# Attention block and quantised feed-forward on 8 cores: first feed-forward groups placed in the last four attention chunks, weights loaded piece by piece

## What was changed

- The 30 slots that have no projections (four chunks of six slots, and six behind them) each get one of the first 30 hidden-layer groups of tile 0, in the same three PSUM banks as the projections; the GELU of each follows on ScalarE. Pass 2 begins with the last two groups of the tile.
- `WfcT` and `WpjT` are four tensors each, laid over pass 1's buffers so that each piece can be loaded as soon as what it lies on is done: `WfcT` from slot 372 on, `WpjT` from slot 384 on. The transposed tile 0 is fetched at slot 378.
- In tile 0 the output is computed piece by piece of `WpjT`, for all four groups of rows at once, two of them in other PSUM banks.
- The bf16 copy `x1b` is no longer written from SBUF for every chunk; a DMA from DRAM to DRAM makes it for a whole tile, for tile 0 in pass 1 and for the others in pass 2.
- The search for the maximum lies in slots 24 to 168 instead of 16 to 131, the rounding in 174 to 370 instead of 137 to 382. GpSimd rounds one job ahead, and VectorE adds the low-rank part one slot later.
- The load of `ktm` is issued in slot 1 of a chunk instead of slot 0, that of `x` in slot 2 instead of 1, and the transpose of `ap` in slot 5 of its own chunk instead of slot 0 of the next; the square root and the reciprocal of the first layer norm come later in the chunk.

```diff
...
     NSLOT = NT1 * NG
-    W0 = 16
-    WS = W0 + (NSLOT - W0) * 5 // 16
+    W0 = 24
+    WS = W0 + (NSLOT - W0) * 2 // 5
...
     slot_wmax = [W0 + j * (WS - W0) // NJ for j in range(NJ)]
-    slot_half = [QS0 + i * (NSLOT - 2 - QS0) // (2 * NJ) for i in range(2 * NJ)]
+    slot_half = [QS0 + i * (NSLOT - 14 - QS0) // (2 * NJ) for i in range(2 * NJ)]
...
+    def rounded_at(n):
...
+        first = [0] if n == QS0 else []
+        return first + [i // 2 + 1 for i in half_at(n) if i % 2 == 0 and i // 2 + 1 < NJ]
...
             ring_uses.append(("q", n))
+        else:
+            ring_uses.append(("f", n - NSLOT))
...
             ring_uses.append(("l", i))
+    NFILL = NG + NS * (NCH + 1) - NSLOT
...
     d_kT, d_oT = sems("d_kT", 2), sems("d_oT", 2)
-    d_wf, d_wp, d_bp, d_x1T = sems("d_wf", 4), sems("d_wp", 4), sem("d_bp"), sem("d_x1T")
+    d_wf, d_wp, d_bp, d_x1T, d_xb = (sems("d_wf", 4), sems("d_wp", 4), sem("d_bp"),
+                                     sem("d_x1T"), sems("d_xb", 2))
...
     sb2 = lambda name, shape, dt: s2.enter_context(nc.sbuf_tensor(name, shape, dt))
-    WfcT = sb2("WfcT", [128, 8 * FF], BF16)
+    WfcT = [sb2(f"WfcT{i}", [128, 8 * 1024], BF16) for i in range(4)]
...
     x1_fm = sb2("x1_fm", [128, 8 * T1], BF16)
-    WpjT = sb2("WpjT", [128, 32 * D], BF16)
+    WpjT = [sb2(f"WpjT{i}", [128, 8 * D], BF16) for i in range(4)]
...
     R2 = lambda k, gr: rows2[:, 4 * k + gr % 4:4 * k + gr % 4 + 1]
-    pF = [s2.enter_context(nc.psum_tensor(f"pF{i}", [128, 512], F32)) for i in range(4)]
+    pFF = [s2.enter_context(nc.psum_tensor(f"pF{i}", [128, 1024], F32)) for i in range(2)]
+    pF = lambda n: pFF[n % 4 // 2][:, n % 2 * 512:n % 2 * 512 + 512]
...
                 e.wait_ge(a_qe, i + 1)
+            elif kind == "f":
+                e.wait_ge(a_g, i + 1)
...
         for i in range(4):
-            e.wait_ge(d_x1[i], 8 * NCH)
+            e.wait_ge(d_x1[i], 4 * NCH)
...
             for s in range(NS):
-                if s == 0:
-                    if c + 1 < NCH:
-                        sp_kT(e, c + 1)
-                    if c > 0:
-                        sp_oT(e, c - 1)
-                if s == 1:
+                n = NG + NS * c + s
+                if s == 1 and c + 1 < NCH:
+                    sp_kT(e, c + 1)
+                if s == 2:
                     sp_x(e, c)
-                sp_jobs(e, NG + NS * c + s)
-        e.wait_ge(p_o, NCH)
-        sp_x1T(e, 0)
-        sp_oT(e, NCH - 1)
+                if s == 5:
+                    sp_oT(e, c)
+                if n == NSLOT - 6:
...
+                    e.wait_ge(v_ring, 2 * NJ + NB)
+                    for i in range(2):
+                        e.wait_ge(d_qs[i], 8 * NJ)
+                    sp_x1T(e, 0)
+                if n == NSLOT:
+                    load_wpj(e, 0)
+                if c == NCH - 1 and s == 4:
+                    e.wait_ge(p_o, NCH)
+                    load_wpj(e, 1)
+                sp_jobs(e, n)
+        load_wpj(e, 2)
+        e.wait_ge(p_wo, 2 * NCH)
+        load_wpj(e, 3)
...
         e.dma_start(out=bpb[:], in_=bproj_d.broadcast_to([128, D])).then_inc(d_bp, 16)
-        for gr in range(2):
-            sp_xr(e, gr)
-        for b in range(4):
-            e.dma_start(
-                out=WpjT[:].rearrange("p (c f) -> p c f", f=D)[:, b * 8:b * 8 + 8, :],
-                in_=wpq_d[b * 1024:b * 1024 + 1024, :]
-                .rearrange("(c p) f -> c p f", p=128).transpose([1, 0, 2])).then_inc(d_wp[b], 16)
-        for gr in range(2, NCH):
+        for gr in range(NCH):
...
             e.wait_ge(d_y[i], 4 * NCH)
+    def load_wpj(e, b):
+        e.dma_start(
+            out=WpjT[b][:].rearrange("p (c f) -> p c f", f=D),
+            in_=wpq_d[b * 1024:b * 1024 + 1024, :]
+            .rearrange("(c p) f -> c p f", p=128).transpose([1, 0, 2])).then_inc(d_wp[b], 16)
...
     def sp_jobs(e, n):
-        if n >= NSLOT:
-            return
...
                 sp_ring(e, NJ + i + NRING)
-        for i in half_at(n):
+        for i in half_at(n - 1):
...
         if c >= 4:
-            e.wait_ge(d_x1[c % 4], 32 * (c // 4))
+            e.wait_ge(d_x1[c % 4], 16 * (c // 4))
...
             e.wait_ge(p_h1, NFC * t)
+        e.wait_ge(d_xb[t % 2], 16 * (t // 2 + 1))
...
                     pool_xf(e, c // CPT + 2)
-                if s == 0 and c == NCH - CPT:
-                    load_wfc(e)
+                if n == NSLOT - 12:
+                    e.wait_ge(p_qkv, NSLOT - 16)
+                    for i in range(4):
+                        e.wait_ge(d_x1[i], 16)
+                    pool_xb(e, 0)
+                    load_wfc(e, 0)
+                if n == NSLOT - 6:
+                    e.wait_ge(p_qkv, NSLOT - 8)
+                    load_wfc(e, 1)
+                if n == NSLOT:
+                    e.wait_ge(p_qkv, NSLOT)
+                    load_wfc(e, 2)
+                    load_wfc(e, 3)
...
                     pool_state(e, c)
-                if s == 3 and c >= 2:
+                if s == 5 and c >= 2:
...
                 e.wait_ge(d_bp, 16)
+            if gr % CPT == 0 and gr // CPT + 1 < NT1:
+                pool_xb(e, gr // CPT + 1)
...
                     .transpose([1, 0, 2])).then_inc(d_xf[t % 2], 16)
-    def load_wfc(e):
...
-        e.wait_ge(p_qkv, NSLOT)
-        for i in range(2):
-            e.wait_ge(d_qs[i], 8 * NJ)
-        for qq in range(4):
-            e.dma_start(
-                out=WfcT[:].rearrange("p (c f) -> p c f", f=FF)[:, :, qq * 1024:qq * 1024 + 1024],
-                in_=wfq_d[:, qq * 1024:qq * 1024 + 1024]
-                .rearrange("(c p) f -> c p f", p=128).transpose([1, 0, 2])).then_inc(d_wf[qq], 16)
+    def load_wfc(e, qq):
...
+        if qq == 0:
+            for i in range(2):
+                e.wait_ge(d_qs[i], 4 * NJ)
+        e.dma_start(
+            out=WfcT[qq][:].rearrange("p (c f) -> p c f", f=1024),
+            in_=wfq_d[:, qq * 1024:qq * 1024 + 1024]
+            .rearrange("(c p) f -> c p f", p=128).transpose([1, 0, 2])).then_inc(d_wf[qq], 16)
...
+    def pool_xb(e, t):
...
+        e.dma_start(out=x1b_d[t * T1:(t + 1) * T1, :], in_=x1s_d[t * T1:(t + 1) * T1, :]
+                    ).then_inc(d_xb[t % 2], 16)
     def pool_jobs(e, n):
-        for i in half_at(n):
-            if i % 2 == 0:
-                j = i // 2
-                r = NJ + NB + j
-                m = weight_rows(j)[2]
-                if j == 0:
-                    e.wait_ge(v_gm, 4)
-                e.wait_ge(d_ring[r % NRING], 16 * (r // NRING + 1))
-                w = wst[r % NRING]
-                e.tensor_scalar(w[:], w[:], sim[:, m:m + 1], MAGIC, OP.mult, OP.add
-                                ).then_inc(g_t1, 1)
+        for j in rounded_at(n):
+            r = NJ + NB + j
+            m = weight_rows(j)[2]
+            if j == 0:
+                e.wait_ge(v_gm, 4)
+            e.wait_ge(d_ring[r % NRING], 16 * (r // NRING + 1))
+            w = wst[r % NRING]
+            e.tensor_scalar(w[:], w[:], sim[:, m:m + 1], MAGIC, OP.mult, OP.add
+                            ).then_inc(g_t1, 1)
...
         e.dma_start(out=x1s_d[c * 128:(c + 1) * 128, :], in_=xr1[c % 4][:]
-                    ).then_inc(d_x1[c % 4], 16)
-        e.dma_start(out=x1b_d[c * 128:(c + 1) * 128, :], in_=xr1[c % 4][:]
...
                     pe_qkv(e, n)
+                else:
+                    pe_h(e, n - NSLOT, wait_bank(e, ("f", n - NSLOT))[:])
...
         for t in range(NT1):
-            e.wait_ge(d_x1T, 16 * (t + 1))
-            for fc in range(NFC):
+            for fc in range(NFILL if t == 0 else 0, NFC):
                 n = NFC * t + fc
-                if t == 0 and fc % 8 == 0:
-                    e.wait_ge(d_wf[fc // 8], 16)
+                if t == 1 and fc < 4:
+                    e.wait_ge(v_r2, fc // 2 + 1)
...
                     e.wait_ge(a_g, n - 3)
-                for dc in range(8):
-                    mm = e.matmul(pF[n % 4][:],
-                                  WfcT[:, dc * FF + fc * 128:dc * FF + fc * 128 + 128],
-                                  x1_fm[:, dc * T1:(dc + 1) * T1],
-                                  start=(dc == 0), stop=(dc == 7))
-                mm.then_inc(p_h1, 1)
+                pe_h(e, n, pF(n))
             if t == 0:
-                pass1_done(e)
-                e.wait_ge(v_r1, 2 * NCH)
+                pe_y_first(e)
+                continue
...
                 gr = CPT * t + ic
-                if gr >= 2:
-                    e.wait_ge(v_r2, gr - 1)
+                e.wait_ge(v_r2, gr - 1)
...
                     for fc in range(NFC):
-                        if gr == 0 and hf == 0 and fc % 8 == 0:
-                            e.wait_ge(d_wp[fc // 8], 16)
...
                                       h_sb[:, fc * T1 + ic * 128:fc * T1 + ic * 128 + 128],
-                                      WpjT[:, fc * D + hf * 512:fc * D + hf * 512 + 512],
```

(91 more changed lines are left out.)

## The program it belongs to

```python
def layer(x):                                   # x: (8, 8192, 1024) f32
    x = layernorm(x + attn(x))                  # chunked linear attention, 8 heads of 128
    return layernorm(x + ffn(x))

def attn(x):
    q, k, v = x @ Wq.T, x @ Wk.T, x @ Wv.T      # per head
    o = causal_linear_attention(q, k, v)        # state += k^T v; out = q state + mask(q k^T) v
    denom = max(|sum(q * cumsum(k))|, 1)
    return (rmsnorm(o / denom) * norm_w) @ Wo.T

def fake_quant_weight(w):                       # symmetric, per tensor, 8 bits
    scale = max(|w|) / 127
    return clip(round(w / scale), -128, 127) * scale

def ffn(x):                                     # 1024 -> 4096 -> 1024
    h = x @ fake_quant(W_fc).T + b_fc + 2 * (x @ A_fc.T) @ B_fc.T
    h = gelu(h)
    return h @ fake_quant(W_proj).T + b_proj + 2 * (h @ A_proj.T) @ B_proj.T
```

## Baseline

| what | value |
|---|---|
| time, median of 3 runs | 3114.92 us (3105.65 to 3126.05) |
| time of the profiled execution | 3108.49 us |
| its span, slowest core (core 7) | 3107.0 us |
| spans of all cores | 3086.7 to 3107.0 us |
| mean granted TensorE clock, all cores | 0.971 to 0.977 |
| TensorE busy | 2894.8 us (93%) |
| VectorE, ScalarE, GpSimd busy | 905.1, 916.9, 504.8 us |
| DMA traffic | 331.06 MB, mean 107 GB/s |

### One profiled run, no edit

The page is one execution under the profiler, slowest core; times in us unless marked ns, Lnnn a source line. Parts: engine busy times, 40 slices in busy tenths (PEclk is TensorE's granted clock), DMA queues, the critical chain, the costliest instruction groups (busy, mean ns, idle before and its releaser), DMA issues.

```text
span 3107.0 us, 40994 instructions; the slowest of 8 cores (3086.7 to 3107.0 us)
## 1 busy us (share of the span) xinstructions
PE 2894.8 (93%) x14470; PEld 1339.5 (43%) x14470; DVE 905.1 (29%) x1872; ACT 916.9 (30%) x1569; POOL 504.8 (16%) x482
## 2 busy tenths in 40 slices
PE   5789999988989898399999999999999999999998
PEld 2344444443444344244444444444444444444443
DVE  1567765555555465401100100110010010011001
ACT  1233333332333233133233223223323322322331
POOL 1112222222222222201100110110110011011001
PEclk9899999999999999799999999999999999999999
DMA  9998997976877775951210210121121021012101
GB/s 149 172 206 221 221 188 174 184 153 156 171 177 167 162 181 140 227 173 41 68 41 28 68 55 21 61 68 28 41 68 41 28 68 55 29 53 68 35 34 41
DMA packets 307318, 331.06 MB, mean 107 GB/s; under 512 B 210368, under 2 KB 235200, under 8 KB 307104
## 3 DMA queue, kind: packets, MB, share of 16 engines
q1 hardware_dynamic: 252336, 210.82, 28.1%
q0 software_dynamic: 54784, 117.62, 16.5%
HBM read 202.72 MB, written 100.66 MB: 98 GB/s over the span
## 4 chain that ended last, share of the span: by engine, by line
PE 83%; DMA 7%; DVE 3%; issue 3%; SPq 2%; POOL 1%; DVEq 0%; ACT 0%; POOLq 0%; ACTq 0%
PE pP L586 28%; PE pF L568 28%; PE pR L453 10%; PE pR L509 6%; PE pR L458 5%; DMA o2f<-ap 5%; SPq L310 1%; PE pR L536 1%; DMA wst<-wfcT 1%; DMA WqT<-wqT 1%; PE pA L494 1%; PE pA L497 1%; PE pS L485 1%; DVE xr L672 1%; DVE qo L741 1%
## 5 line engine op out<-in xcount | busy, mean ns | idle before, releaser
L586 PE MATMUL pP<-WpjT,h_sb 128*128 128x512 bf16 x4096 | 886.7, 379 | 0.0
L568 PE MATMUL pF<-x_fm,WfcT 128*128 128x512 bf16 x4096 | 886.7, 379 | 0.0
L586 PEld LDWEIGHTS pP<-WpjT,h_sb 128*128 128x128 bf16 x4096 | 400.8, 98 | 483.3
L568 PEld LDWEIGHTS pF<-x_fm,WfcT 128*128 128x128 bf16 x4096 | 400.8, 98 | 483.3
L915 ACT ACTIVATE h_sb<-pF,bfc_sb,svm 128x512 bf16<-128x512 f32 x512 | 395.9, 777 | 436.8 <-PE pF L568 436.6
L509 PE MATMUL pR<-WoT,o2f 128*128 128x512 bf16 x1024 | 273.1, 416 | 132.1 <-DMA o2f<-ap 76.8
L436 POOL DMA_DIRECT2D y<-xr x64 | 36.6, 572 | 1568.8 <-DVE xr L765 1556.8
L453 PE MATMUL pR<-x_fm,WqT 128*128 128x512 bf16 x1024 | 252.1, 396 | 42.2 <-DMA WqT<-wqT 34.0
L752 DVE SCALAR_TENSOR_TENSOR xr<-pP,svm,xr 128x1024 f32<-128x1024 f32 x64 | 82.2, 1284 | 666.1 <-PE pP L586 666.1
L458 PE MATMUL pR<-WvT,x_fm 128*128 128x512 bf16 x1024 | 242.9, 385 | 3.2 <-DMA WvT<-wvT 2.1
L880 ACT ACTIVATE junk<-xr 128x1024 bf16<-128x1024 f32 x64 | 67.6, 1056 | 601.6 <-DVE xr L752 601.6
(11 more groups left out here) (82 smaller groups left out, 1755.4 us busy)
## 6 DMA issues: line engine op xcount, KB each, us to landing
wst<-wfcT SPq DMA_DIRECT2D x64, 512.0 KB, 6.7
xr<-x SPq DMA_DIRECT2D x64, 512.0 KB, 5.5
x1s<-xr POOLq DMA_DIRECT2D x64, 512.0 KB, 3.7
wst<-wprojT SPq DMA_DIRECT2D x64, 512.0 KB, 5.0
xr<-x1s SPq DMA_DIRECT2D x64, 512.0 KB, 3.8
y<-xr POOLq DMA_DIRECT2D x64, 512.0 KB, 3.0
x_fm<-xT POOLq DMA_DIRECT2D x16, 1024.0 KB, 17.1
x1b<-xr POOLq DMA_DIRECT2D x64, 256.0 KB, 5.3
```

The costliest lines, as they stand in the source:

```text
L568: mm = e.matmul(pF[n % 4][:], WfcT[:, dc * FF + fc * 128:dc * FF + fc * 128 + 128], x1_fm[:, dc * T1:(dc + 1) * T1], start=(dc == 0), stop ...
L586: mm = e.matmul(pP[gr % 2][:, hf * 512:hf * 512 + 512], h_sb[:, fc * T1 + ic * 128:fc * T1 + ic * 128 + 128], WpjT[:, fc * D + hf * 512:fc ...
```

## On the chip

Faster: a run takes 4.5% less time than it did.

The changed kernel takes 0.9545 of the time of before (95% interval 0.9461 to 0.9629), so it is 4.5% faster. The profiled execution took 2968.75 us (span 2967.2 us on core 2) against 3108.49 us. The ratio leaves out executions in the slow state, in which a die runs at a lower granted clock: of the changed kernel two of four (3016.17 and 3515.75 us, against 2968.75 and 2979.11), of the kernel before one of four (3531.02 us).

The account below looks back on a forecast made before the run. The prediction took TensorE to bound pass 2, and attacked the stretch before it, where TensorE was busy for only 32.1 of 79.3 us. It summed 3114.9 - 36 - 12 = 3067 us, range 3035 to 3097.

Parts of the forecast that it names:

- 36 us for moving the first feed-forward groups into the end of pass 1: Last projection through tile 0's hidden layer: about 95 us plus 3.5 for the last two groups, 98.5 against 134.6.
- 12 us for all else: Rest of pass 1: 12 us saved net, from TensorE's waits on the residual add (55.4 us) and transposed output (37.5).
- Pass 2 is bound by TensorE and the change leaves all tiles but the first as they are: Pass 2: each tile takes 55.25 us for the hidden layer and 55.25 for the output, without a gap.
- the 51.8 of 30 groups: Pass 2, tile 0: 30 of 32 hidden-layer groups, 1.73 us each, leave for the end of pass 1.
- The stretch behind the last projection grows from 79 to about 95 us: Between last projection and pass 2: 80 us of TensorE work plus 15 us allowed for waits, instead of 79.3 us.
- WpjT in four pieces costs nothing: Tile 0's output: the last WpjT piece is needed about 41 us after the output starts, so no cost.
- The clock was counted only behind the last projection: Between last projection and pass 2: granted clock 0.72; TensorE's 32.1 us busy there become some 28 at full clock.
- Denser rounding and the loads would cost something: Rest of pass 1: denser rounding, and x1's first transpose and WfcT loads in chunks 58 and 59, reduce the 12 us.
- The strongest way to the other side: Last chunks: each Wo waits some 20 us; chunks 25 to 59 slow by 1 us each; the 36 are lost, 3125 us.

## Review

### Why the prediction was wrong

The forecast of 3067 us summed two gains, 36 us for moving the first feed-forward groups into the end of pass 1 and 12 us for all else. The first was about the right size on six of the eight cores; the second was far too small.

**Main cause of the measured outcome.** Most of the gain has nothing to do with the feed-forward groups. It comes from VectorE adding the low-rank part of the quantised weights one slot later. The 33 chunks 25 to 58 took 659.5 us and take 576.2, 83 of the 140 us by which the slowest core's span fell. Before, VectorE's program had that add ahead of the residual add of the first half of `Wo`, and the matmul it adds comes behind `Wo` on TensorE. So VectorE idled for TensorE, and then TensorE idled, 47.5 us in 18 waits, for the PSUM bank that VectorE hadn't emptied yet. With this move alone the kernel before took 0.975 of its time (the whole change: 0.9545), that stretch took 571 to 587 us and the waits were gone. With it undone in the changed kernel, the stretch went back to 625 to 632 us. Late rounding by GpSimd made the longest of the waits longer: with the rounding one job ahead alone the stretch took 618 to 632 us, still with 18 waits for the residual add, but none over 2.0 us.

Point by point:

- *Pass 2 is bound by TensorE and the change leaves all tiles but the first as they are.* Right: from the last `Wo` to the end it went from 1781.3 to 1736.7 us. The 44.6 us are the 51.8 of 30 groups less some 7, of which 3.8 are a wait of TensorE for the last GELU (on every core), which the sum had left out.
- *The stretch behind the last projection grows from 79 to about 95 us.* It grew from 81.3 to 88.9 on core 7, 104.1 on the slowest core of the profile and 116.6 on core 0. Net saving with pass 2's part: 37, 22 and 9 us against 36 forecast. The mechanism is right: on core 7 TensorE was busy for 80.9 us, against 80 in the sum, and idle for 8, against 15. The size is that of six of the eight cores (80 to 89 us). On core 0 TensorE waited 33.7 us in one piece for the transpose of tile 0, which took 52.1 us from issue to landing, against 26.6 on core 2 and 17 to 24 on the others. A 2 MB piece of `WfcT` was issued within 2 us of it, but so it was on all eight cores; what made it that long on some of them was not tested.
- *WpjT in four pieces costs nothing.* Right: the output of tile 0 shows no wait on a load.
- *12 us saved in the rest of pass 1.* This is the step that failed. From the start to the last projection the kernel became 118 us shorter on core 2 and 141 on core 7. The 55.4 us of waits on the residual add and the 37.5 on the transposed output were read and named, but what holds them up was not looked up, and a round allowance was made. Most of them went: chunks 25 to 58 keep 4 us of waits on core 2, and chunks 0 to 25 keep 11.2 us there for the transposed output, 2.7 on core 7. The forecast also named GpSimd's late rounding; rounding ahead alone saved 1.3%, and in the changed kernel it is worth nothing (0.9502 of before without it, 0.9545 with it, the intervals overlap).
- *The clock was counted only behind the last projection.* Between chunks 25 and 58 of the kernel before the granted clock was 0.96 on average: it fell to 0.50 ten times, each time with a wait of 4.2 to 6.2 us, and is 1.00 without them. The Trainium skill, page "TensorE: Matmul & The Clock Gate", section "HAM oscillation — how this bites in real kernels", describes a matmul kernel in which waits for DMAs between bursts of matmuls bring the array back to half rate; this case's trace agrees, with 0.50 at each of those ten waits. Of the 85 us by which this stretch became shorter on core 7, 67.5 are idle time and 17.5 are busy time of TensorE (590.1 to 572.6 us, though with 25 more matmuls); the latter is what the clock gave back, at least. With the add put back into its old slot in the changed kernel none of the waits lasted over 2.53 us, and the clock was 0.99.
- *Denser rounding and the loads would cost something.* The rounding didn't: VectorE's busy time in chunks 25 to 58 rose from 355 to 382 us while the stretch got shorter. Where the first loads and the transpose of tile 0 fall, the kernel did become slower: from chunk 58 to the last projection core 7 took 34.8 us instead of 31.6, and five other cores were slower there too, by up to 8 us.
- *The strongest way to the other side: each `Wo` of the last chunks waits some 20 us, chunks 25 to 59 become slower by 1 us each, 3125 us.* Neither happened: on core 2 TensorE waited 3.9 us for the transposed output behind the last projection, against 39.3 before. The 3125 us don't follow from their terms either (3067 + 36 + 35 = 3138).

**What stays open.** Chunks 0 to 25 went from 445 to 458 us, on the four cores of before whose clock was never held at 0.81, to 401 to 406 us on the six such cores after: some 50 us between the medians, of which some 20 are busy time of TensorE, whose mean granted clock there rose from 0.95–0.97 to 0.99 (some low-rank matmuls also moved behind chunk 25). With the transposed output issued earlier alone the stretch took 420 to 448 us, some 17 less, and the waits for it fell from 21.2 to 6.0 us. With the bf16 copy by tiles alone it took 433 to 450 us, some 13 less, without shortening those waits; what the copy takes away was not isolated. With the low-rank add a slot later alone it took 438 to 457 us. The rest, some 20 us, may be the slower pace of the search for the maximum, the rounding jobs that left chunks 18 to 25, or the parts acting together; none of that was tried. Nor was the length of the transpose of tile 0 (landed after 17 us on one core and 52 on another).

### What to carry to other kernels

When TensorE waits on another engine in the rows, don't stop at the name: go to one such wait in the timeline and read what that engine did just before. If it idled for TensorE's own later work, two in-order programs hold each other, and moving one instruction behind the one that frees the buffer can give back the whole wait, as it did here. A list of small moves beside the headline of a change deserves as much care in the sum as the headline, and of the waits the longer ones are to be priced with the clock that falls with them.

### What the runs showed of the hardware

- Few longer waits brought the clock down, many shorter ones hardly. Between chunks 25 and 58 the kernel before had ten waits of 4.2 to 6.2 us and a granted clock of 0.50 at each of them, 58 us in total (0.96 on average); at its waits of up to 2.0 us the clock stayed at 1.00. With the add put back in the changed kernel there were 35.2 us in 20 waits and 9.4 in 9 others, none over 2.53 us, and the clock fell to 0.50 at two of them only (0.99 on average).
- One transpose of 512 x 1024 bf16 from DRAM landed 17 to 24 us after its issue on six cores, after 26.6 on core 2 and after 52.1 on core 0 of the same execution. It held SyncE's queue for 39.87 us on core 0, and the small transpose of `k` was issued only behind it. On core 2, where it held the queue for 8.82 us, the next transposed output landed 27.35 us after its issue; in chunks 0 to 25 of core 7 the median was 3.6.
- A granted clock of 0.81 came on some cores of a die and not on the others: on cores 2 and 3 in the changed kernel, in one stretch of 162 us each, and not on cores 0 and 1. Before, it came on cores 4 to 7 in 11 to 14 short stretches, 74 to 88 us in all.
